# Moving the query projections of an attention kernel to the head of each pass

## The edit

Both query projections move to steps 0 and 2 of pair 0. The output projection of a pair's chunk 0 moves from step 1 of the next pair to step 9 of its own, that of chunk 1 stands in step 4 of the next pair throughout. VectorE makes the products of the first projection, its sums and copies, and the products of the second ahead of the row sums of chunk 0, and the rest of the second rope after the first diagonal sum. `add_out` follows the output projections, and GpSimd splits Wo and Wq some steps earlier.

```diff
--- before.py
+++ after.py
@@ -635,19 +635,15 @@
                 before = not (first and b == 0 and p == 0)
                 more = not (last and b == B - 1)
                 hoisted = not more and p == 1
-                projections = NPROJ + 2 * n + 2 + (2 if more and p == 1 else 0)
-                if v == 1 and before:
-                    if b == 0 and p == 1:
-                        pe.wait_ge(wo_ready, g + 1)
-                    project_out(m - 2, 1 - p, 0, projections)
-                if v == (3 if hoisted else 6 if p == 1 else 4) and before:
-                    project_out(m - 1, 1 - p, 1, projections)
-                if more and p == 0 and v in (6, 8):
-                    if b == B - 1 and v == 6:
+                projections = NPROJ + 2 * n + 2 + (2 if more else 0)
+                if more and p == 0 and v in (0, 2):
+                    if b == B - 1 and v == 0:
                         pe.wait_ge(wq_ready, g + 2)
                     if before:
-                        pe.wait_ge(y_added, m)
-                    queries(n + 1, (b + 1) % B, v // 8)
+                        pe.wait_ge(y_added, m - 1)
+                    queries(n + 1, (b + 1) % B, v // 2)
+                if v == (3 if hoisted else 4) and before:
+                    project_out(m - 1, 1 - p, 1, projections)
                 if hoisted:
                     if v in (5, 6):
                         i = 2 * v - 10
@@ -660,8 +656,10 @@
                         router_by_tokens(0, SD[:, 0, :])
                 if v == 9 and not more:
                     row_sums(n, p, 1)
-                if v == 9 and hoisted:
-                    project_out(m, p, 0, projections, (1, 0))
+                if v == 9:
+                    if b == 0 and p == 0:
+                        pe.wait_ge(wo_ready, g + 1)
+                    project_out(m, p, 0, projections, (1, 0) if hoisted else (0, 1))
 
             def body(g, first=False, last=False):
                 for b in range(B):
@@ -1088,12 +1086,12 @@
                         if first and b == 0 and u == 2:
                             rotated_low(8)
                             rotated_low(9)
-                        if u == 9 and b == 0:
+                        if u == 7 and b == 0:
                             if not isinstance(g, int) or g >= 1:
                                 wait_apart(pool, y_done, 8 * g, pool_passed)
                             wait_apart(pool, o_in, 16 * (g + 1), pool_passed)
                             split(WOr, WOh, WOl, wo_ready)
-                        if u == PU + 9 and b == 0 and not last:
+                        if u == PU + 3 and b == 0 and not last:
                             wait_apart(pool, q_in, 16 * (g + 2), pool_passed)
                             wait_apart(pool, proj_done, NPROJ + 4 * g + 4, pool_passed)
                             split(WQr, WQh, WQl, wq_ready)
@@ -1381,17 +1379,18 @@
                         if before:
                             inverse_sums(m - 1, 1)
                             normalise(m - 1, 1)
-                            if more and p == 1:
-                                rope_parts(i + 1, 1)
-                            add_out(m - 2, b if p == 1 else 1 - b, 0)
                             split_context(m - 1, 1)
                         else:
                             dve.wait_ge(rope_done, NPRE)
                             dve.wait_ge(ks1_stored, 16)
+                        if more and p == 0:
+                            rope_products(i, 0, [(rope_done, i)])
+                            rope_parts(i, 0, [(qs_in[k], QT * (n + 1)) for k in range(2)]
+                                       + ([(last_k_stored, 16 * 3)] if first and b == 0 else []))
+                            rope_products(i + 1, 1, [(rope_done, i + 1)])
                         inverse_sums(m, 0)
                         if early:
-                            if before:
-                                add_out(m - 1, b if p == 1 else 1 - b, 1)
+                            add_out(m - 1, b if p == 1 else 1 - b, 1)
                             if p == 0:
                                 attention_stats(0)
                             else:
@@ -1399,14 +1398,11 @@
                                     new_x_norm(0, half)
                             normalise(m, 0)
                             split_context(m, 0)
-                        elif p == 0:
-                            if before:
-                                add_out(m - 1, 1 - b, 1)
-                            normalise(m, 0)
-                            split_context(m, 0)
                         else:
                             normalise(m, 0)
                             split_context(m, 0)
+                            if before:
+                                add_out(m - 1, b if p == 1 else 1 - b, 1)
                         if early and p == 0:
                             attention_norm(0, 0)
                             attention_norm(0, 1)
@@ -1416,16 +1412,11 @@
                                 transposed(NB // 2 + i, SD[:, i % 2, :])
                         diagonal_sums(n, p, 0)
                         if more and p == 0:
-                            rope_products(i, 0, [(rope_done, i)])
+                            rope_parts(i + 1, 1)
                         diagonal_sums(n, p, 1)
-                        if more and p == 1:
-                            add_out(m - 1, b, 1)
-                        if more and p == 0:
-                            rope_parts(i, 0, [(qs_in[k], QT * (n + 1)) for k in range(2)]
-                                       + ([(last_k_stored, 16 * 3)] if first and b == 0 else []))
                         diagonal_sums(n, p, 2)
-                        if more and p == 0:
-                            rope_products(i + 1, 1, [(rope_done, i + 1)])
+                        if more or p == 0:
+                            add_out(m, b, 0)
                         if early and p == 1:
                             router_read(0, SD[:, 0, :])
```

## The computation

```python
x = x + _layernorm(_L0_attn_ref(_layernorm(x), Wq, Wk, Wv, Wo, bo))
x = x + _layernorm(_L0_ffn_ref(_layernorm(x), ...))

# _L0_attn_ref: N_HEADS = 32, N_GROUPS = 8, D_HEAD = 64, D_MODEL = 256
q = _rope((h @ Wq).reshape(N, S, 32, 64).transpose(0, 2, 1, 3))
k = _rope((h @ Wk).reshape(N, S, 8, 64).transpose(0, 2, 1, 3))
v = (h @ Wv).reshape(N, S, 8, 64).transpose(0, 2, 1, 3)
k, v = repeat(k, 4), repeat(v, 4)
scores = (einsum('bhsd,bhtd->bhst', q, k) + alibi) / 8
scores = 30.0 * tanh(scores / 30.0)
probs = softmax(where(causal, scores, -inf))
ctx = einsum('bhst,bhtd->bhsd', probs, v)
return ctx @ Wo + bo
```

## The kernel as it stood

| | |
|---|---|
| median of 3 runs | 1363.86 us (1362.31 to 1364.35) |
| the profiled execution's own time, and its span | 1364.48 us, 1362.8 us |
| mean granted TensorE clock, share of full speed | 0.958 |
| TensorE busy (matmul) | 1231.9 us, 90% |
| VectorE busy | 911.1 us, 67% |
| ScalarE busy | 759.9 us, 56% |
| GpSimd busy | 614.5 us, 45% |
| chain that ended last | PE 61%; DVE 18%; issue 8%; SPq 8%; DMA 3%; ACT 1% |
| idle of TensorE ahead of the scores' first matmul (L569) | 71.2 us, of which the copy of the queries ended 50.4 us |
| one pass, from the end of one second rope to the next (411.77 to 469.73 us) | 57.96 us |

### One profiled run, no edit

How to read it: one execution, slowest core, us unless ns; L and a number is a source line. 1 busy time by engine, 2 the same in 40 slices (tenths; PEclk the granted TensorE clock), 3 DMA queues, 4 the chain that set the end, 5 groups by cost and what they waited for, 6 DMA issues and landing times.

```text
span 1362.8 us, 20726 instructions
## 1 busy us (share of the span) xinstructions
PE 1231.9 (90%) x6448; PEld 844.5 (62%) x6448; DVE 911.1 (67%) x1378; ACT 759.9 (56%) x976; POOL 614.5 (45%) x550
## 2 busy tenths in 40 slices
PE   5988989889898988989889898898777899999997
PEld 4745656556565655656556565565445788888886
DVE  7748577685866858677595776848767856455554
ACT  4465666666566665656656566655753444233333
POOL 2466556665565664656565566655551430000000
PEclk9989989999999999999999999998878999999998
DMA  4694250523405144150532505235101210000000
GB/s 160 228 284 95 55 132 1 132 52 81 116 16 131 29 102 90 41 131 7 124 68 63 131 0 131 46 79 117 39 26 53 82 47 1 16 1 15 0 15 15
DMA packets 56518, 100.68 MB, mean 74 GB/s; under 512 B 25449, under 2 KB 31977, under 8 KB 56073
## 3 DMA queue, kind: packets, MB, share of 16 engines
q1 hardware_dynamic: 56475, 100.14, 28.5%
HBM read 34.89 MB, written 14.81 MB: 36 GB/s over the span
## 4 chain that ended last, share of the span: by engine, by line
PE 61%; DVE 18%; issue 8%; SPq 8%; DMA 3%; ACT 1%; DVEq 0%; POOL 0%; ACTq 0%
PE PS L457 22%; PE PS L588 14%; PE PS L569 7%; PE PS L570 7%; PE PS L723 6%; SPq L366 5%; PE PS L604 3%; DMA QSb<-ST 3%; SPq L369 2%; DVE ts L1181 2%; DVE ST L1196 1%; DVE EO L1187 1%; DVE EO L1180 1%; DVE EO L1188 1%; DVE ST L1198 1%
## 5 line engine op out<-in xcount | busy, mean ns | idle before, releaser
L878 ACT ACTIVATE PR<-PS 128x1024 f32<-128x1024 f32 (+1 forms) x320 | 301.2, 941 | 346.6 <-PE PS L570 342.0
L569 PE MATMUL PS<-QSa,KKa 128*128 128x512 f32 (+3 forms) x768 | 272.7, 366 | 71.2 <-DMA QSb<-ST 50.4
L898 ACT ACTIVATE PR<-PR 128x1024 f32<-128x1024 f32 (+1 forms) x320 | 313.5, 980 | 0.0
L588 PE MATMUL PS<-PR,VS 128*64 128x512 f32 (+3 forms) x1536 | 303.0, 525 | 0.0
L1038 POOL TENSOR_SCALAR_AFFINE_SELECT PR<-PR 128x256 f32<-128x256 f32 x256 | 138.3, 555 | 280.9 <-ACT PR L898 280.9
L570 PE MATMUL PS<-QSb,KKb 68*128 68x512 f32 (+3 forms) x768 | 261.8, 357 | 0.0
L569 PEld LDWEIGHTS PS<-QSa,KKa 128*128 128x128 f32 x768 | 148.4, 193 | 137.8 <-issue 101.6
L588 PEld LDWEIGHTS PS<-PR,VS 128*64 128x64 f32 x1536 | 105.1, 145 | 164.0 <-issue 149.3
L457 PE MATMUL PS<-XTh,WF 128*128 (+1 forms) x528 | 179.3, 400 | 3.5 <-DVE yacc L1461 1.8
L1047 POOL TENSOR_TENSOR sumf<-sumf,PR 128x1024 f32<-128x1024 f32 x64 | 155.8, 2434 | 10.6 <-POOL sumf L1047 8.6
L570 PEld LDWEIGHTS PS<-QSb,KKb 68*128 68x128 f32 x768 | 149.9, 195 | 15.0
(11 more groups left out here) (138 smaller groups left out, 2126.6 us busy)
## 6 DMA issues: line engine op xcount, KB each, us to landing
QSa<-ST SPq DMA_DIRECT2D x256, 128.0 KB, 2.5
QSb<-ST SPq DMA_DIRECT2D x128, 128.0 KB, 2.5
KKa<-ks_scratch SPq DMA_DIRECT2D x64, 128.0 KB
WFr<-in_wf SPq DMA_DIRECT2D x17, 384.0 KB, 3.0
ks_scratch<-ST SPq DMA_DIRECT2D x6, 1024.0 KB, 4.2
v_scratch<-V SPq DMA_DIRECT2D x2, 2048.0 KB, 7.7
KKb<-ks_scratch SPq DMA_DIRECT2D x32, 128.0 KB
VS<-v_scratch SPq DMA_DIRECT2D x16, 256.0 KB, 3.0
```

The source lines that it names most:

```text
L569: pe.matmul(dst, KKa[b][:, keys], QSa[:, 2 * p + hh, q], start=True, stop=False)
L588: mm = pe.matmul(CTX[s0 // CH][DH * hh:DH * (hh + 1), s0 % CH:s0 % CH + w], VS[b][:, t, :], PR[:, u % NP, col:col + w], start=v in CHUNK_S ...
L878: act.activation(PR[:, u % NP, 0:w], SC[:, u % 2, 0:w], ACT.Tanh, scale=1.0 / (CAP * DH ** 0.5)).then_inc(tanh_done, 1)
L898: act.activation(PR[:, u % NP, 0:w], PR[:, u % NP, 0:w], ACT.Exp, scale=CAP).then_inc(exp_done, 1)
```

## A guess before measuring

The prediction took TensorE to bound the attention passes: 1363.9 us less 84 us for pauses and their clock loss, plus 6 us for new waits on VectorE, gives 1286 us, range 1266 to 1322 us.

## On the chip

Run time went down by 4.9%.

The changed kernel takes 1296.96 us (median of 4 runs, 1295.17 to 1298.31) against 1364.0 us for the kernel before (also the median of 4): a ratio of 0.951, 95% interval 0.9494 to 0.9527, or 67 us less.

A forecast was written before the change was run, and what follows sets the result against it.

The forecast's parts named there:

- What bounds the pass, and what the pause costs: In the attention passes TensorE sets the pace; 15 pauses for copies cost 3.9 us plus 1.7 us clock each, 84 us.
- No copy is late any more: The second rope ends over 20 us earlier, in the pass's first half; copies need 9.6 us and land before use.
- The second projection does not wait for the first one's products: At the head of the pass, VectorE has read the first projection's banks about 1 us before TensorE comes back.
- What VectorE gives back: New waits for VectorE in the new order take 0.4 us per pass, 6 us in all.
- The prediction's own way to the other side: Second or output projection waits for VectorE like the old pause, row sums 1 us more: about 1379 us; slower 0.05.

## Looking back

### Why the prediction was right in its outcome, and which step missed

**The main cause.** The kernel became 67 us faster because the first head pair's queries are copied early enough. Before, the second rope ended too late; TensorE stood still for 4.1 us per pass (45.2 us in 11 waits between 150 and 850 us) until the last of twelve copies had landed, and the granted clock fell to 0.68 in the 4 us behind. After the change the copies are in time in every pass (0.9 us of waiting, once, at the start of the first pass), and the clock is 1.00 through the attention passes. Both directions were tried. With everything of the change in place but the copies held back to about their old time, the kernel took 1365.98 us, and nothing of the gain was left. With nothing of the change, but with two copies instead of twelve (the other ten left out, stale queries used), it took 1283.01 us.

One pause in the kernel before (TensorE's timeline, then windows of 4 us):

```profile
416.09 1.89 PE L588 MATMUL PS<-PR,VS 128*64 128x512 f32 x8
...
422.72 0.50 PE L569 MATMUL PS<-QSa,KKa 128*128 128x512 f32 x1 [4.06 <-DMA QSb<-ST]
...
424.35 3.03 PE L588 MATMUL PS<-PR,VS 128*64 128x512 f32 x8
```

```profile
420.00:424.00 4.00, 1.28 (x4) 0.84 (x4) 3.86 (x6) 0.24 (x1) 2.50 (x4) 0.90 0.94 209
424.00:428.00 4.00, 4.00 (x14) 1.46 (x14) 1.00 (x2) 1.54 (x2) 0.41 (x1) 0.68 0.92 203
```

The same eight matmuls of a context product take 1.89 us ahead of the pause and 3.03 us behind it.

**What bounds the pass, and what the pause costs: held.** The prediction priced the pause at 3.9 us and the clock loss behind it at 1.7 us per pass, 84 us in 15 passes. Fewer copies in the old order gained 1363.79 - 1283.01 = 80.8 us, 5.4 us per pass. There are 15 pauses, as forecast: 12 of them are put down to the copies in the trace and 3 to nothing it shows. They are a little longer than 3.9 us, which was a mean with one wait of 1.2 us at the start of the first pass in it. The clock was nearly a third of this term, and it was worth adding it to the wait: the busy time of TensorE fell too, from 1231.9 to 1201.5 us in the changed kernel and to 1203.7 us with fewer copies, for the same 6448 matmuls. The Trainium skill, "TensorE: Matmul & The Clock Gate", section "What's actually happening", says that a gate sets the array's clock to 1.2 or 2.4 GHz by how busy the array has been. The trace agrees: 0.90 and 0.68 granted around and behind the pause, means over 4 us with some of the lower level in them, and 1.00 elsewhere.

**No copy is late any more: held, but not by the distance that was forecast.** The prediction had the second rope end in the first half of the pass, over 20 us earlier. Its last step and the scores that need the copies, in the changed kernel:

```profile
432.65 1.30 DVE L1196 TENSOR_TENSOR ST<-EO,ST 128x1024 fp32r<-128x1024 f32 x1
```

```profile
449.54 0.40 PE L569 MATMUL PS<-QSa,KKa 128*128 128x512 f32 x1
```

The rope ends at 433.95 us, 15.6 us ahead of that use. Before it ended at 413.01 us, and TensorE wanted the queries at 422.72 - 4.06 = 418.66 us, 5.65 us later. So the rope moved by about 10 us against its use, half of what was forecast, and it ends at about the middle of the pass. SyncE starts the copies at 434.06 us, so the rope still sets their start. They need 9.6 us, which leaves about 6 us to spare; 4.1 us were missing before, so the smaller move was enough.

**The second projection does not wait for the first one's products: held but for the first pass.** In the pass around 415 us VectorE has read the banks at 412.50 + 1.22 = 413.72 us, and TensorE comes back at 414.38 us, 0.66 us later (about 1 us was forecast). In the first pass TensorE waits 6.7 us at this place, once: VectorE starts those products only at 92.15 us, behind a wait of its own. The thin place in the other passes was two steps on, at the output projection.

**What VectorE gives back: the step that failed.** The prediction took 0.4 us per pass for new waits on VectorE, 6 us in all. The changed kernel is 1296.96 - 1283.01 = 14.0 us slower than the old order without its pause: this is what the new order costs, against 6 us. The sum of 80.8 - 14.0 = 66.8 us is the measured gain. The prediction's own way to the other side was that the output projection would wait for VectorE as long as the old pause, with the same clock loss; it does wait there, but for 1.5 us, and the clock stays at 1.00. The term was too small because VectorE's work was taken to last as long in its new place as in the old one. The first rope does not: its last two steps now run beside GpSimd's sums of the full blocks. TensorE, then VectorE, then GpSimd in the changed kernel (timelines; start us, us, instruction, idle before):

```profile
423.80 0.39 PE L457 MATMUL PS<-WOh,CTh 128*128 128x256 f32 x1 [1.58 <-DVE ts L1179]
```

```profile
414.45 0.69 DVE L1186 TENSOR_TENSOR EO<-EO,ts 128x512 f32<-128x512 f32 x1
415.33 2.62 DVE L1194 CAST ST<-EO 128x1024 fp32r<-128x1024 f32 x1 [0.20 <-DVE EO L1186]
417.99 3.30 DVE L1196 TENSOR_TENSOR ST<-EO,ST 128x1024 fp32r<-128x1024 f32 x1
421.39 1.23 DVE L1178 TENSOR_TENSOR EO<-PS,CS 128x1024 f32<-128x1024 f32 x1
422.53 1.22 DVE L1179 TENSOR_TENSOR ts<-PS,CS 128x1024 f32<-128x1024 f32 x1
```

```profile
414.46 2.94 POOL L1045 TENSOR_TENSOR sumf<-PR 128x1024 f32<-128x1024 f32 x1 [4.01 <-ACT PR L896]
417.58 2.62 POOL L1045 TENSOR_TENSOR sumf<-sumf,PR 128x1024 f32<-128x1024 f32 x1 [0.18 <-POOL sumf L1045]
420.81 2.70 POOL L1045 TENSOR_TENSOR sumf<-sumf,PR 128x1024 f32<-128x1024 f32 x1 [0.60 <-ACT PR L896]
```

The rope's copy starts at 415.33 us, inside GpSimd's first sum (414.46 to 417.40 us), and ends 0.55 us after it. The subtraction starts at 417.99 us, inside the second sum (417.58 to 420.20 us), and ends at 421.29 us, 1.09 us after it. With GpSimd's sums cut to an eighth (the rest left out) they took 0.69 and 1.23 us, so each looks as if it had waited out the rest of the sum and then run. Together they cost 2.62 + 3.30 - 0.69 - 1.23 = 4.0 us. In the 14 passes behind the first, where the first rope is not slowed, that is 56 us, most of the 62.5 us by which VectorE's busy time grew (911.1 to 973.6 us). And it is passed on: the products of the second projection start at 421.39 us, the banks are read at 423.75 us, and the output projection, for which TensorE was ready 1.58 us earlier, waits for that. With the short sums VectorE's steps ahead of the rope's last two take as long as before; VectorE has read the banks at 409.64 + 1.21 = 410.85 us, and TensorE comes for them 2.3 us later:

```profile
409.64 1.21 DVE L1180 TENSOR_TENSOR ts<-PS,CS 128x1024 f32<-128x1024 f32 x1
```

```profile
413.16 0.39 PE L457 MATMUL PS<-WOh,CTh 128*128 128x256 f32 x1
```

A rope longer by 4.0 us turns these 2.3 us of room into a wait of 1.7 us, and 1.58 us are seen. GpSimd pays as well: its first sum takes 2.94 us, where it takes 2.40 us in the second head pair of the same pass.

DMAs are ruled out by the trace: no DMA moved between 415.00 and 421.30 us of the changed kernel.

```profile
415.00:421.30 6.30, 6.30 (x33) 4.45 (x33) 6.05 (x3) 4.33 (x7) 5.52 (x3) 1.00 0.00 0
```

The Trainium skill, "SBUF — State Buffer", section "Who interferes with whom", says that VectorE and GpSimd share one pair of SBUF ports as an exclusive lock, and that a VectorE cast, where it runs in a mode that uses both ports, or a `tensor_tensor` with both inputs in SBUF can be blocked by a GpSimd instruction that reads SBUF. The trace agrees: both kinds of VectorE instruction lose time, and each ends about its own undisturbed duration after the sum does (0.55 us for 0.69 us, 1.09 us for 1.23 us). Which port was held, and in which mode the cast ran, is not seen in a trace.

**How much of it is this collision.** The cut of GpSimd's sums was worth 36.1 us in the new order (1296.96 to 1260.85 us) and 15.0 us in the old one without its pause (1283.01 to 1268.01 us). So about 21 us come from the new order meeting the long sums, and 18.4 us of TensorE's waits at the output projection between 150 and 850 us went with them. The 6.7 us in the first pass stayed. That 21 us is more than the 14.0 us that were given back has a plain reason: with the short sums the new order is 7.2 us faster than the old one. The other 15 us are what shorter sums bring in either order. That they come through the splits of the contexts and through GpSimd's masks is likely (in the old order TensorE's 7.9 us of waits for masks between 150 and 850 us went with the cut), but it was not tried apart. Nor was it tried to move the first rope alone away from the sums in the new order.

**It could have been read beforehand.** The trace of the kernel before has what looks like the same collision on other instructions, VectorE first, then GpSimd:

```profile
414.04 1.72 DVE L1252 CAST CTh<-CX 128x512 fp32r<-128x512 f32 x1
415.79 2.78 DVE L1254 TENSOR_TENSOR CTl<-CX,CTh 128x512 fp32r<-128x512 f32 x1
...
421.00 0.43 DVE L1252 CAST CTh<-CX 128x512 fp32r<-128x512 f32 x1
421.47 0.77 DVE L1254 TENSOR_TENSOR CTl<-CX,CTh 128x512 fp32r<-128x512 f32 x1
```

```profile
413.07 2.40 POOL L1047 TENSOR_TENSOR sumf<-PR 128x1024 f32<-128x1024 f32 x1 [3.32 <-ACT PR L898]
415.65 2.37 POOL L1047 TENSOR_TENSOR sumf<-sumf,PR 128x1024 f32<-128x1024 f32 x1 [0.18 <-POOL sumf L1047]
418.20 2.58 POOL L1047 TENSOR_TENSOR sumf<-sumf,PR 128x1024 f32<-128x1024 f32 x1 [0.18 <-POOL sumf L1047]
```

The split of a context takes 1.72 and 2.78 us beside the sums and 0.43 and 0.77 us seven microseconds later. The new order puts instructions of the same kind, on twice as many elements, beside those sums.

### What to carry to other kernels

A pause of the bounding engine has to be priced with the clock behind it: here 4.1 us of waiting came with about 1.7 us of lost clock in each pass (0.90 and 0.68 granted in two stretches of 4 us). When instructions move, their durations do not move with them: look at what the other engines do at the new place, and look in the trace before for an instruction of the same kind that is already slower than its twin. A late transfer can be cured by starting it earlier or by making it shorter; here the shorter one in the old order was worth 80.8 us (with stale queries, so it shows the price and is no kernel to use), the earlier one 67 us.

### What was not expected of the hardware

With the change in place but the copies held back, TensorE paused for 2.58 us in one pass (its timeline):

```profile
423.29 0.50 PE L569 MATMUL PS<-QSa,KKa 128*128 128x512 f32 x1 [2.58 <-DMA QSb<-ST]
```

The granted clock was 1.00 in the 4 us up to 424 us and 0.57 in the 4 us behind, 1.7 us of clock lost. Around the pause of 4.06 us in the kernel before it was 0.90 and 0.68, also 1.7 us. TensorE's busy time says the same: 1234.7 us with the shorter pauses, 1231.9 us with the longer ones, 1201.5 us with neither. The pause of 1.58 us in the changed kernel left 1.00. So in these runs the pause that was shorter by a third was no cheaper in clock, and the shortest one cost none. The other surprise is the size of the collision: a VectorE cast of 128x1024 took 2.62 us beside a GpSimd sum and 0.69 us without it, almost four times as long.
